# Four final relus of each turn of a threshold search, on GpSimd instead of VectorE

## What was changed

In the turns that have a relu of this kind (all but the first of a stage, so five of six), GpSimd does it at the turn's start, ahead of its first chunk, under a semaphore of its own. The two at a stage's end stay on VectorE.

```diff
-FINALS_DVE = STEPS * 2 * FINAL_DUOS + FINAL_DUOS
+FINALS_DVE = 2 * FINAL_DUOS
+FINALS_POOL = (2 * STEPS - 1) * FINAL_DUOS
...
+            def final(t, s):
+                pool.wait_ge(m.tau_ready, b * (STEPS * 2 * EVALS) + (nth(s, t) // 2 * EVALS + EVALS))
+                for j in range(FINAL_DUOS):
+                    for e in range(2):
+                        last = pool.tensor_scalar(R[:, t, j, e, :], R[:, t, j, e, :], neg_tau[:, t, 2 * j + e:2 * j + e + 1], 0.0, ALU.add, ALU.max)
+                    last.then_inc(m.r_final_pool, 1)
...
                     last = turn(s, pair) == 2 * STEPS - 1
+                    if turn(s, pair) > 0:
+                        final(PAIRS[1][0] if pair == PAIRS[0] else PAIRS[0][0], s - 1 if pair == PAIRS[0] else s)
                     chunk(slot(s, pair, 0))
...
-                            before = n // 2 * FINAL_DUOS + (t % 2) * FINAL_DUOS
-                            pe.wait_ge(m.r_final_dve, b * FINALS_DVE + (before + u // 2 + 1))
+                            if tail:
+                                pe.wait_ge(m.r_final_dve, b * FINALS_DVE + (t % 2 * FINAL_DUOS + u // 2 + 1))
+                            else:
+                                pe.wait_ge(m.r_final_pool, b * FINALS_POOL + (n // 2 * FINAL_DUOS + u // 2 + 1))
...
                     elif coming < STEPS:
-                        if last_s >= 0:
-                            finals(other[0], last_s)
                         first_sums(pair, s, 0)
...
                         chunk(at + 1)
                         update(pair, 0)
-                        finals(other[0], last_s)
                         sums(1, 0)
```

More of the change, by code:

```diff
@@ L333, in shared @@
     m.mem_scores_done, m.mem_max_ready, m.R_ready = sem("mem_scores_done"), sem("mem_max_ready"), sem("R_ready")
+    m.r_final_pool = sem("r_final_pool")
     m.tau_ready, m.r_final_dve, m.r_final_act = sem("tau_ready"), sem("r_final_dve"), sem("r_final_act")
```

## What the kernel has to compute

```python
def entmax15(x):
    x = (x - max(x)) / 2.0
    ...                      # tau_star: the threshold at which the weights sum to 1
    return square(clip(x - tau_star, 0.0, None))

for _ in range(3):           # NUM_STEPS
    scores = einsum('bhsd,hnd->bhsn', xi, K) * beta      # 8 heads, 256 memory rows
    w = entmax15(scores)
    xi = einsum('bhsn,hnd->bhsd', w, V)
out = xi.transpose(0, 2, 1, 3).reshape(B, S, H * hd) @ Wo.T
```

## Baseline

| | |
|---|---|
| median of 3 runs | 2006.91 us (2006.51 to 2006.92) |
| profiled execution, its own time | 2004.42 us |
| span of its profile | 2002.6 us |
| mean granted TensorE clock | 0.968 |
| PE busy | 1813.5 us (91%) |
| DVE busy | 1347.5 us (67%) |
| ACT busy | 1029.9 us (51%) |
| POOL busy | 616.4 us (31%) |

### One profiled run, no edit

How to read it: one execution, slowest core, us unless ns; L and a number is a source line. 1 busy time by engine, 2 the same in 40 slices (tenths; PEclk the granted TensorE clock), 3 DMA queues, 4 the chain that set the end, 5 groups by cost and what they waited for, 6 DMA issues and landing times. The chain is left out here.

```text
span 2002.6 us, 26486 instructions
## 1 busy us (share of the span) xinstructions
PE 1813.5 (91%) x8514; PEld 1482.5 (74%) x8514; DVE 1347.5 (67%) x4175; ACT 1029.9 (51%) x2458; POOL 616.4 (31%) x1048
## 2 busy tenths in 40 slices
PE   6775589999899899999999999999999999999898
PEld 5654477778777787778777777777777777777787
DVE  4999974444999985443899995443899996453311
ACT  3766545552666654552577653553466754554111
POOL 0444525540344331220234431221243441222022
PEclk9886799999999999999999999999999999999899
DMA  4222217731223213220222233220232221420264
GB/s 134 79 79 95 88 57 262 252 132 51 92 83 106 97 61 116 74 74 31 84 93 93 92 98 106 74 74 11 67 121 92 93 85 54 146 75 22 96 209 150
DMA packets 87097, 195.27 MB, mean 98 GB/s; under 512 B 10352, under 2 KB 37744, under 8 KB 86960
## 3 DMA queue, kind: packets, MB, share of 16 engines
q1 hardware_dynamic: 84272, 191.47, 28.3%
q10 hardware_dynamic: 2688, 2.11, 0.3%
HBM read 165.62 MB, written 27.92 MB: 97 GB/s over the span
## 5 line engine op out<-in xcount | busy, mean ns | idle before, releaser
L580 PE MATMUL bank<-tT_hi,w_parts 128*128 128x512 f32 x800 | 289.9, 422 | 19.2 <-ACT act_g L598 10.2
L1299 DVE BATCH_NORM_STATS2 bn_True<-r_True 128x6 f32<-128x512 f32 x432 | 268.9, 692 | 2.3 <-ACT r_True L1143 2.3
L890 POOL TENSOR_SCALAR r_True<-R_True,tau_True 128x256 f32<-128x256 f32 x432 | 197.0, 476 | 169.0 <-DVE tau_True L1325 169.0
L1143 ACT ACTIVATE r_True<-R_True,neg_tau_True 128x256 f32<-128x256 f32 x432 | 179.4, 498 | 82.3 <-DVE tau_True L1325 82.3
L563 POOL TENSOR_TENSOR act_g<-act_g,cwB 128x512 f32<-128x512 f32 x88 | 112.0, 1273 | 352.5 <-ACT act_g L598 352.5
L1593 POOL TENSOR_SCALAR prob_of<-prob_of,rinv_of 128x128 f32<-128x128 f32 x192 | 100.4, 541 | 332.7 <-DVE rinv_of L1787 332.7
L945 PE MATMUL bank<-fold_G,wT_True 128*128 128x256 f32 x768 | 175.7, 382 | 26.5 <-ACT R_True L1133 18.1
L580 PEld LDWEIGHTS bank<-tT_hi,w_parts 128*128 128x128 f32 x800 | 153.2, 191 | 57.3 <-DVE hidden L606 13.2
L590 PE MATMUL bank<-wd,hidden 128*128 128x256 f32 x800 | 192.9, 385 | 1.2 <-DVE hidden L606 1.2
L1133 ACT ACTIVATE R_True<-bank,one_less_max_True 128x256 f32<-128x256 f32 x288 | 111.8, 471 | 156.0 <-DVE one_less_max_True L1279 156.0
L945 PEld LDWEIGHTS bank<-fold_G,wT_True 128*128 128x128 f32 x768 | 143.0, 190 | 52.0 <-issue 25.6
(11 more groups left out here) (266 smaller groups left out, 3833.5 us busy)
## 6 DMA issues: line engine op xcount, KB each, us to landing
w_parts<-halves SPq DMA_DIRECT2D x132, 512.0 KB, 3.4
first_w<-halves SPq DMA_DIRECT2D x32, 512.0 KB, 3.3
w_parts<-halves SPq DMA_DIRECT2D x16, 1024.0 KB, 5.6
halves<-parts_beside_first SPq DMA_DIRECT2D x25, 512.0 KB, 3.0
wd<-in_wd SPq DMA_DIRECT2D x100, 128.0 KB, 3.4
halves<-parts_False SPq DMA_DIRECT2D x24, 512.0 KB, 2.9
cwB<-cw_dram SPq DMA_DIRECT2D x32, 256.0 KB, 3.9
tT<-in_units SPq DMA_DIRECT2D x25, 256.0 KB, 3.7
```

The costliest lines, as they stand in the source:

```text
L580: last = pe.matmul(self.ps[bank[which]][:, :], self.wgu[:, n % BUFS, w, which, c, :], t[:, c, :], start=(i == 0), stop=(i == len(terms) - 1))
L890: last = pool.tensor_scalar(r[:, i, j, e, :], R[:, pair[i], j, e, :], BIG, tau[:, i, 2 * j + e:2 * j + e + 1], ALU.min, ALU.max)
L1143: last = act.activation(r[:, i, j, e, :], R[:, pair[i], j, e, :], ACT.Relu, bias=neg_tau[:, pair[i], 2 * j + e:2 * j + e + 1])
L1299: dve.bn_stats(bn[:, k % 2, i, j, :], r[:, i, j, :, :].rearrange("p e n -> p n e")).then_inc(m.stats_done, 1)
```

## A guess before measuring

VectorE was taken to bound the search turns, with TensorE close behind. Of 1.05 us freed in each of 20 turns, 0.5 was taken off, leaving 11 us: 2007 - 11 = 1996 us, range 1986 to 2006.

## Measured

Run time went up by 4.2%.

| | before | after |
|---|---|---|
| median | 2006.71 us (4 runs) | 2090.44 us (4 runs, 2086.86 to 2092.34) |
| ratio to before | | 1.0423, 95% interval 1.0410 to 1.0435 |
| profiled execution, span | 2002.6 us | 2088.2 us |
| mean granted TensorE clock | 0.968 | 0.946 |
| DVE busy | 1347.5 us | 1328.7 us |

The account below looks back on a forecast made before the run.

Parts of the forecast that it names:

- VectorE sets the pace of a turn of the threshold search, and 1.05 us per turn leave it: Search turns: VectorE is busiest, 33.82 of 35 us; moving one group of four relus in 20 turns frees 21 us.
- GpSimd takes 474 ns for one such operation: Moved final relus at the turn's start: 474 ns each on GpSimd against VectorE's 347, all four done at about 579.2.
- TensorE's transposes slide by 0.4 us, which rarely comes back: Turn's start: transposes, squares and first scores come some 0.4 us later; VectorE reads those scores only after about 5 us.
- In each stage's last turn GpSimd also weighs its first chunk later: Last turn of each stage: GpSimd's weighing comes later, and VectorE waits for it after half its first sums; no separate size.
- I take off 0.5 us of the 1.05 per turn: Allowance for later results in the 20 changed turns: 0.55 us per turn remains, 11 us in all.
- The strongest way to the other side: If TensorE closes each turn, later transposes cost 0.4 us in 20 turns, 8 us: 2015 us; slower by over 0.2%: 0.10.

## Review

### Why the prediction was wrong

The kernel was forecast at 1996 us (1986 to 2006), a little faster, and took 2090.44, 4.2% slower.

**VectorE sets the pace of a turn of the threshold search, and 1.05 us per turn leave it: right in three of the four stages, for the first part of a turn.** There the first threshold update of a middle turn came 6.37 us after the turn's start in the changed kernel, against 7.43 before. In the first sequence's stage it came after 7.50 us against 7.44, and VectorE had waited 1.47 us for the first scores already in the kernel before, in its four middle turns, so that in these TensorE closed that part of the turn. The prediction had read one turn of a later stage.

**GpSimd takes 474 ns for one such operation: this is the step that failed.** I took that price from GpSimd's clipping sweeps, which have the same shape and type but do min then max. The moved relu does add then max and took 1137 ns. The main cause of the 84 us is this price. With GpSimd's operation changed to min then max, in the same place and on the same tiles, it took 475 ns and the kernel 2006.39 us, ratio 0.9998 to the kernel before; with the same two steps as max then min it took 1133 ns and the kernel 2085.71 us. Both kernels leave the relu out, and only one of them is fast, so the unclipped values don't explain it. Nor do the place, the writing in place or the place of the per-row operand: of ten forms, run out of place as an extra in the kernel before, add then max took 1151 ns, and add then mult, with the per-row operand first as well, 472; min then max took 474 and the seven others 918 to 1278. Why GpSimd prices the forms so stays open. The Trainium skill, GPSIMD Engine Reference, section 4.1, calls elementwise work with one input roughly line rate on this engine. Here the same relu takes 347 ns on VectorE and 1137 on GpSimd, 3.3 times as long, so the measurement decides.

**TensorE's transposes slide by 0.4 us, which rarely comes back: mis-sized with that price, and more hung on it.** The four relus were complete 4.8 us after the threshold, instead of 2.1 in the forecast, and the transposes began 2.59 us after it, instead of 0.75 before and about 1.1 in the forecast. TensorE waited 1.90 and 1.57 us, and VectorE, which I had counted on reading the scores only after about 5 us of other work, waited 5.76 us for the first of them. Its idle time ahead of the maxima of the scores in the last three stages went from 22.9 to 96.6 us.

**TensorE's clock was not in the forecast.** Behind those waits the granted clock was 0.76 (a mean between 1.2 and 2.4 GHz) in a stretch of 16 us in which it had been 1.00 (2.4 GHz), and 16 score matmuls took 6.43 us instead of 3.72. With idle matmuls that filled the two holes, and relus as late as ever, the clock stayed at 1.00, the scores took 3.72 us again, and the kernel 2069.66 us. The three middle turns in which the clock had fallen became 9.8, 8.7 and 8.8 us shorter in the last three stages, so the clock carries about 27 us of the loss; 20.8 us of it came through, since the filler had no such hole to fill in the last turns and lengthened them by 2.6, 1.6 and 1.5 us.

**"In each stage's last turn GpSimd also weighs its first chunk later" (the chunk of expert work that GpSimd multiplies by its weights, and VectorE then waits for): right, and too small in the sum.** With GpSimd doing the four operations as an extra whose results nobody used, the kernel took 2015.92 us; the last turn of the second sequence's stage was 41.03 us against 36.76, and VectorE waited 102.5 us in all for the weighed chunks against 89.1, as it did in the changed kernel. Of the 84 us some 13 are this wait, by its growth. What clock and chunks leave, about 43 us, I put down to the late relus less VectorE's saving, an estimate by difference; some 12 us of it lie in the first sequence's stage (187.1 us before and 199.0 after, from its first turn's last threshold to its last turn's).

**"I take off 0.5 us of the 1.05 per turn": too little, even at the price that I had assumed.** With min then max nothing was left of the gain. GpSimd starts weighing the expert chunk when ScalarE has made it, and with VectorE's relus gone and ScalarE's work behind the transposes 0.6 us later, this weighing fell on VectorE's small two-input products: one of 16 columns took 1.26 us instead of 0.17, and the first threshold came 7.45 us after the turn's start, as before. A second such product took 0.56 us on the way to the second threshold, and middle turns took 40.31 us against 39.74. That the products end with the weighing is shown in the timelines; that the gain would come back without it was not tried. In the first sequence's stage, which has no experts beside it, the first threshold did come earlier (6.38 us against 7.44), but VectorE then waited 3.08 us for its first scores instead of 1.47, and the second threshold took longer (11.20 us against 9.85): there the later transposes took the gain. The Trainium skill, SBUF — State Buffer, section "Who interferes with whom", says that a VectorE instruction with two SBUF inputs contends with a GpSimd instruction that reads SBUF, and that the port pair they share is an exclusive lock; the trace agrees, the product ending at 585.87 and the weighing at 585.83.

**The strongest way to the other side, 2015 us**, had the mechanism, later transposes with TensorE closing the turn, but priced it with the same 474 ns: 8 us, where 84 were measured. At the price of 474 ns it wasn't met either: the kernel with min then max took 2006.39 us.

### What to carry to other kernels

Price an operation for another engine from a row with the same arithmetic steps in the same order on that engine; shape and type are not enough on GpSimd. Where no such row exists, that price is the widest term of the sum, and a wait of TensorE for it may bring a slower clock behind it. And work taken off a busy engine shifts what runs beside it: look for two-input operations that will now coincide with GpSimd's.

### What the runs showed of the hardware

- On GpSimd, 128 x 256 float32, `tensor_scalar`: min then max 474 ns, add then mult 472; but max then min 1135, add then max 1151, subtract then max 1140, max then subtract 1278, add then max with constants alone 1072, and single add 942, mult 918, max 934. A single add took twice as long as add then mult, a single max twice as long as min then max.
- A VectorE product of 16 columns grew from 0.17 to 1.26 us beside a GpSimd product of 128 x 512; VectorE's `bn_stats` kept its pace beside GpSimd (eight in 4.90 us beside the four relus, 4.91 without them). VectorE's own four final relus held it for 1.42 us where GpSimd ran its four extra operations beside them, against 1.05 in the kernel before.
- Two waits of TensorE of 1.90 and 1.57 us, 0.66 us of transposes between them, were followed by slower matmuls in the three middle turns of the second sequence's stage (16 in 6.43, 5.39 and 6.48 us, against 3.72 before). Behind waits of 0.96 and 1.57 us, in the turn ahead of them, the clock stayed at 1.00 and 16 took 3.69 us.
